# Rope rows of the odd heads: copied by ScalarE instead of transferred, in every group of the attention

## What was changed

For h = 1, ScalarE copies `RR` into the ring in every group (`rope_again`, four copies a group), and SyncE no longer issues those 28 transfers. The waits of the reader and of the writer of `RR` are counted anew. The transfers for h = 0 stay.

```diff
         def filled_from(h, r):
-            return fill_from[h] - (16 if r < BY_HAND else 0)
+            return fill_from[h] - (16 if h == 0 and r < BY_HAND else 0)
+
+        def filled(h, r, g, first_half):
+            if h:
+                return filled_from(h, r) + 32 * g + (16 if first_half else 32)
+            return filled_from(h, r) + FILLS * g + (FILLS - 16 if first_half else FILLS)
...
-                if i < RD and not (at_first(g) and i < BY_HAND):
+                if h == 0 and i < RD and not at_first(g):
                     sp.dma_start(S[0:KR, :, 2 * r + h, :].bitcast(F32), RR[:].bitcast(F32)).then_inc(s_fill[h][r], 16)
...
             def rope_upper(grp):
                 g = grp.g
                 if after(g, 1):
-                    for h in range(2):
-                        for r in range(RD):
-                            act.wait_ge(s_fill[h][r], filled_from(h, r) + FILLS * g - 16)
+                    for r in range(RD):
+                        act.wait_ge(s_fill[0][r], filled_from(0, r) + FILLS * g - 16)
...
+            def rope_again(i):
+                def stage(grp):
+                    g = grp.g
+                    if not at_first(g):
+                        act.wait_ge(s_rl, g + 1)
+                        act.wait_ge(s_st, 4 * (g * ND + i - RD) + 4)
+                        act.activation(S[0:KR, :, 2 * i + 1, :], RR[:], ACT.Copy).then_inc(s_fold, 1)
+                return stage
...
                 slots_of += [some(i, 2)] + late_on.get(i, []) + [some(i, 3), (shifts(k), lag)]
+                if i >= ND - 3:
+                    slots_of.append((rope_again(i - ND + 3), own))
+                if i == 0:
+                    slots_of.append((rope_again(3), NOW))
...
-                if b == 0 and at_first(g) and i < BY_HAND:
-                    pe.wait_ge((s_pre, s_fold)[h], 3 + i)
+                if b == 0 and h == 0 and at_first(g) and i < RD:
+                    pe.wait_ge(s_pre, 3 + i)
+                if b == 0 and h == 1 and i < RD:
+                    pe.wait_ge(s_fold, 3 + RD * g + i)
                 if b == 0:
-                    pe.wait_ge(s_fill[h][r], filled_from(h, r) + FILLS * g + (FILLS - 16 if i < RD else FILLS))
+                    pe.wait_ge(s_fill[h][r], filled(h, r, g, i < RD))
```

## The program it belongs to

```python
k_rope = _rotary_apply(c_kv @ W_k_rope, cos, sin)          # 32 columns, one for all heads
q_rope = _rotary_apply(x @ W_q_rope, cos, sin)
k = (c_kv @ W_k_up).reshape(Bb, Tt, NH, HD)                # 16 heads of 8 columns
q = (x @ W_q).reshape(Bb, Tt, NH, HD)
scores = jnp.einsum('bqhd,bkhd->bhqk', q, k)
scores = scores + jnp.einsum('bqr,bkr->bqk', q_rope, k_rope)[:, None]
scores = jnp.where(causal[None, None], -jnp.inf, scores / scale)
w = jax.nn.softmax(scores, axis=-1)
out = jnp.einsum('bhqk,bkhd->bqhd', w, v).reshape(Bb, Tt, D_MODEL) @ W_o
```

## The kernel as it stood

| quantity | value |
|---|---|
| median time, 3 runs | 900.92 us |
| profiled execution: its own time | 900.55 us |
| profiled execution: span | 898.7 us |
| PE busy over the span | 746.5 us (83%) |
| DVE busy | 606.8 us (68%) |
| ACT busy | 412.9 us (46%) |
| chain that ended last, by engine | PE 55%, DVE 22%, issue 7%, DMA 6%, ACT 5%, POOL 4% |
| mean granted TensorE clock | 0.927 |
| moved by DMA | 140.51 MB |

### One profiled run, no edit

The page is one execution under the profiler, slowest core; times in us unless marked ns, Lnnn a source line. Parts: engine busy times, 40 slices in busy tenths (PEclk is TensorE's granted clock), DMA queues, the critical chain, the costliest instruction groups (busy, mean ns, idle before and its releaser), DMA issues.

```text
span 898.7 us, 19653 instructions
## 1 busy us (share of the span) xinstructions
PE 746.5 (83%) x6313; PEld 515.4 (57%) x6313; DVE 606.8 (68%) x2073; ACT 412.9 (46%) x989; POOL 366.0 (41%) x475
## 2 busy tenths in 40 slices
PE   5888989754989935688989899999999898999980
PEld 2555666531544422466767676766677775666650
DVE  4479999854555533757778788777877774755546
ACT  4366666331111122245555555555555454445444
POOL 2245454334322135760063636354040305676660
PEclk9899999665999976689999999999999999999995
DMA  9999300000999922436674656566554502232219
GB/s 206 295 383 406 115 12 14 13 24 21 307 342 344 285 57 72 124 113 183 235 199 139 188 155 176 164 168 177 140 170 137 138 25 55 80 96 84 76 53 280
DMA packets 116512, 140.51 MB, mean 156 GB/s; under 512 B 11042, under 2 KB 75560, under 8 KB 116166
## 3 DMA queue, kind: packets, MB, share of 16 engines
q1 hardware_dynamic: 106854, 121.96, 46.1%
q0 software_dynamic: 8416, 16.86, 6.2%
q10 hardware_dynamic: 1152, 0.52, 0.2%
HBM read 72.36 MB, written 44.83 MB: 130 GB/s over the span
## 4 chain that ended last, share of the span: by engine, by line
PE 55%; DVE 22%; issue 7%; DMA 6%; ACT 5%; POOL 4%; DVEq 0%; SPq 0%; POOLq 0%; ACTq 0%
PE banks L1959 6%; PE banks L1820 6%; PE bank L1725 4%; DMA sb_S<-sb_mT 3%; PE bank L1973 3%; PE bank L1861 3%; PE bank L1593 3%; POOL sb_R L639 3%; PE bank L1846 3%; PE banks L1822 2%; DVE sb_hT L1150 2%; PE bank L1848 2%; ACT sb_gT L792 2%; DVE sb_mx L1284 2%; PE bank L1847 2%
## 5 line engine op out<-in xcount | busy, mean ns | idle before, releaser
L1284 DVE TENSOR_REDUCE sb_mx<-banks 128x3 f32<-128x384 f32 x256 | 138.9, 555 | 74.5 <-PE banks L1822 71.1
L862 ACT ACTIVATE sb_PT<-bank 128x384 f32<-128x384 f32 x256 | 122.4, 490 | 128.2 <-PE bank L1848 125.7
L1820 PE MATMUL banks<-sb_S 120*128 120x256 f32 x512 | 127.2, 331 | 11.9 <-DVE sb_mx L1284 8.3
L639 POOL DMA_INDIRECT sb_R<-slots_out,sb_gslot x96 | 97.2, 1012 | 53.7 <-issue 28.9
L1846 PE MATMUL bank<-sb_S 122*128 122x256 f32 x256 | 103.3, 404 | 7.2 <-DMA sb_S<-sb_mT 6.1
L656 POOL DMA_INDIRECT rows_in<-sb_xg,sb_srow x64 | 63.3, 989 | 93.1 <-DVEq L1376 75.7
L1820 PEld LDWEIGHTS banks<-sb_S 120*128 120x128 f32 x512 | 81.5, 200 | 26.9 <-DVE sb_mx L1284 15.3
L675 POOL DMA_INDIRECT rows_out<-sb_yd,sb_dest x71 | 69.1, 973 | 36.1 <-DVE sb_dest L1489 22.8
L1959 PE MATMUL banks<-sb_w1d,sb_xdT 128*128 x142 | 74.9, 609 | 1.7 <-ACT sb_xdT L901 1.2
L1822 PE MATMUL banks<-sb_maskq,sb_identb 128*128 128x256 bf16 x256 | 74.4, 291 | 0.0
L1848 PE MATMUL bank<-sb_maskk,sb_identb 128*128 128x256 bf16 x256 | 73.7, 288 | 0.0
(11 more groups left out here) (324 smaller groups left out, 1726.0 us busy)
## 6 DMA issues: line engine op xcount, KB each, us to landing
sb_S<-sb_RR SPq DMA_DIRECT2D x56, 384.0 KB
rows_in<-sb_zrow SPq DMA_DIRECT2D x8, 2080.0 KB, 24.1
sb_w1r<-w SPq DMA_DIRECT2D x32, 512.0 KB, 6.1
sb_w2r<-w SPq DMA_DIRECT2D x32, 512.0 KB, 7.4
sb_S<-parts SPq DMA_DIRECT2D x128, 96.0 KB
parts<-sb_qkh SPq DMA_DIRECT2D x32, 256.0 KB
sb_xd<-rows_in SPq DMA_DIRECT2D x71, 65.0 KB
parts<-sb_qkl SPq DMA_DIRECT2D x16, 256.0 KB
```

The costliest lines, as they stand in the source:

```text
L639: pool.indirect_dma_start(out=R[:, grp.par, t * K0 + k, :], out_offset=None, in_=slots_out[:, :], in_offset=bass.IndirectOffsetOnAxis(ap=g ...
L862: act.activation(PT[:, i % 2, n, :], bank[4 + n % 2][:, P:512], ACT.Exp, scale=SCORE_SCALE).then_inc(s_exp, 1)
L1284: dve.tensor_reduce(m[:, n // GB, n % GB], bank[n % GB][:].rearrange("p (c n) -> p c n", c=4)[:, 1:4, :], AX.X, ALU.max).then_inc(s_maxr, 1)
L1820: pe.matmul(bank[b][:, c * 2 * P:(c + 1) * 2 * P], SQ[0:KM, 2 * r + h, n0:n0 + P], keys, start=(c == 0), stop=False, skip_group_check=True)
```

## Timing with the edit

Change in run time: +1.6%.

The kernel after takes 913.82 us (median of 10 runs, 911.28 to 915.46), the kernel before 899.14 us in the same comparison. The ratio is 1.0161, 95% interval 1.0134 to 1.0187: the change makes the kernel slower by 14.7 us.

What follows compares the result with a forecast made beforehand. The prediction took TensorE to set the pace, not the 28 transfers. From 900.9 us it took off 4 for DMA waits and added 1 for copies: about 898 us, likeliest 897.5, range 893 to 902.

Steps and rivals of the forecast that it cites:

- What bounds the stage: Where the change acts, TensorE sets the pace: busy 43.2 of 47 us at full clock, ScalarE 25.0, DMA share 0.62.
- The gain from fewer transfers: TensorE's DMA waits, 6.1 us for the maxima's transfer and 2.5 for heads' rows: some 4 of 8.6 us come back.
- the rest: Remainder of the 8.6 us: goes to waits on VectorE's maxima and the exponentials, or belongs to the h = 0 transfers.
- The price of the copies: 28 ScalarE copies, 4.2 us more work a group, mostly hidden; those behind the norm cost some tenths, 7 times: about 1 us.
- The 0.3 us: Delay of the next duo's first exponential by a copy placed where ScalarE idled 0.72 us; TensorE has other matmuls meanwhile.
- The strongest way to a slower kernel: Copies hold up score banks' exponentials, 28 x 0.35 = 9.8 us lost less some 4: about 906 us; chance of slower 0.11.
- The range: Forecast kernel time 893 to 902 us, likeliest 897.5; chances: faster by over 0.3% 0.55, within 0.3% 0.34, slower 0.11.

## Afterwards

### Why the prediction was wrong

The main cause: TensorE needs the copy of the rope rows 1.7 us after the start of the next duo's first score matmul (a duo is the work on one pair of heads, 6 us long on average), and the change put it behind the last thing that ScalarE does in a duo. On the timeline of the change that duo began at 620.53 us, TensorE was through with all ahead of the reader at 622.24, the copy ran from 622.46 to 623.52, and the matmul that reads it started at 623.57. Such waits cost 18.9 us: with the same copies at the same places, but into a spare tile that nobody reads or waits for (the odd heads then keep the first group's rope rows), the kernel took 894.89 us instead of 913.82. With the copies into the right place, but two exponentials earlier in ScalarE's order, TensorE never waited for one, and the kernel took 895.88 us.

- **What bounds the stage** was read rightly: TensorE at full clock, 43 of 47 us busy in a group, with ScalarE at 25. It stayed so (42.5 and 27.8 of 47 us with the change); the kernel got slower because TensorE stood more, not because it had more to do.
- **The gain from fewer transfers**, forecast as some 4 us out of 8.6 us of TensorE's waits on DMA, came as forecast in size: with neither transfers nor copies (the odd heads again keep the first group's rope rows) the kernel took 895.1 us against 899.27, 4.2 us less, by the interval 2.0 to 6.5. The way there was a little different. The 8.6 us add a wait of the matmuls (6.1) to waits of the weight loads (2.5); the matmuls alone waited for the heads' rows for 0.9 us, so 7.0 us. Nearly all of that went, not half: the waits for the small transfer of the maxima fell from 6.1 to 0.6 us, and no wait for the heads' rows is left. Some of it came back as waits for VectorE's maxima, which grew from 8.3 to 11.0 us, as the prediction had said of the rest. The maxima's transfer is issued by ScalarE and the removed ones by SyncE, and they still got in each other's way. The Trainium skill's page "DMA: Bandwidth & Descriptors", section "Issuing engines are not separate DMA queues", has transfers run on the same DMA engines whichever engine starts them; these two runs agree.
- **The price of the copies** is the step that failed. The prediction asked only what a copy delays on ScalarE, the next exponential by about 0.3 us, found that harmless, and held most copies to be hidden. The 0.3 us was misread: it took the 0.72 us of idle time ahead of that exponential for room. In the kernel before, ScalarE's sequencer is issuing the maxima's transfer in that time:

```profile
615.06 0.65 ACTq L858 DMA_DIRECT2D sb_S<-sb_mT  x1
```

  The copy stands behind this issue and can't use that time; in the kernel with the spare tile the copy starts at 598.40 us and the exponential at 599.37, so it comes about 1 us later. Even so "harmless" held: these copies cost nothing that can be measured against no copies (894.89 against 895.1 us). But the prediction never asked who reads the copy and when. The edit to TensorE's order had the answer in plain sight: a new wait of the odd head's first maxima matmul for the copy. In place of "about 1 us in all" stands 18.9 us.
- **The strongest way to a slower kernel** that the prediction named, exponentials held up on the path (about 906 us), was the wrong mechanism. The copies into the spare tile hold the same exponentials up by about 1 us each, and the kernel took 894.89 us. (Its sum also took off the gain of 4 us although it let the DMA waits stay; without that it would have been about 911 us, near the measured time by luck.)
- **The range** of 893 to 902 us held neither the time nor the direction. It would have held the kernel whose copies stand two exponentials earlier: 895.88 us.

The transfers had not had this trouble, since SyncE's queue issues them as soon as the ring slot is free and its own order allows, and so not behind ScalarE's work in one order; between 370 and 746 us of the kernel before, the profile shows TensorE waiting for a slot's rows, the heads' own ones, only for 2.5 us seen from its weight loads and 0.9 us seen from its matmuls. The change moved a load that ran ahead into the order of an engine that runs beside TensorE. The Trainium skill's page "Perfetto Trace Analysis", section "Identifying Performance Opportunities", advises to find the gaps of the engine that matters, which instruction releases them, and how that one can start sooner or finish faster. This case agrees: the copy of 1.06 us was not shortened but started sooner, and the gaps of 0.63 and 1.33 us in a group went away.

### What to carry to other kernels

When work moves from a queue to an engine that executes in order, look for the first reader of what it writes and count how long before that reader the new place lets it end; whether the engine has room in sum (25 of 47 us here) says nothing on it. Then put the work into a gap in which the engine waits for the bound engine anyway, at least its own length ahead of the reader. Here the same 28 instructions made the kernel 0.4% faster at one place, 1.6% slower two exponentials (some 4 to 6 us) later, and 3.0% slower 0.3 us after that. And before idle time of an engine is counted as room, see what its sequencer does meanwhile: here 0.65 of 0.72 us were the issue of a transfer that the new work has to stand behind.

### What the runs showed that was not expected

With the copies moved from ahead of the next duo's first exponential to just behind it, 0.33 us later than in the change, the kernel took 927.38 us, and it lost more than its waits add up to. Two of its six groups (from one group to the next) took 48.9 us and four 50.4 to 50.5 us. One of each kind had the same 4.0 us of waits for the copy. In the longer one the granted clock fell behind the third of these waits (windows of that kernel):

```profile
core 0: us, PE busy (x) PEld busy (x) DVE busy (x) ACT busy (x) POOL busy (x), PEclk, DMA share, GB/s
...
579.00:582.00 3.00, 1.87 (x12) 1.18 (x10) 1.92 (x8) 2.30 (x8) 1.05 (x1) 1.00 0.14 39
582.00:585.00 3.00, 2.14 (x24) 1.54 (x24) 0.68 (x2) 1.78 (x3) 2.12 (x3) 0.95 0.27 80
585.00:590.00 5.00, 5.00 (x27) 4.06 (x26) 3.63 (x13) 2.94 (x6) 3.79 (x4) 0.69 0.23 75
590.00:595.00 5.00, 5.00 (x47) 3.77 (x46) 3.61 (x11) 2.75 (x7) 0.97 (x1) 1.00 0.55 190
```

The mean of 0.69 over 5 us lies between the two levels, 2.4 GHz (1.00) and 1.2 GHz. From 579 to 585 us TensorE was busy for 4.0 of 6 us. Such a fall costs about 1.6 us (50.5 - 48.9). The four longer groups are those whose mean clock was under 1.00 (0.93 to 0.97); they make some 6 of the 13.6 us by which it is slower than the change; the other part is 1.1 us for each of seven groups (48.9 against the 47.8 us of most groups of the change), of which longer waits explain 0.8 us (4.0 against 3.2 us in one group of each). Why the clock fell in some groups and not in the others stays open, and that the waits for the copy bring it about is not shown: the kernel before has one such fall too (a mean of 0.66 from 510 to 515 us), where no matmul waited for longer than 0.9 us.

One more: at one wait the view named VectorE's maxima from the side of TensorE's matmul (1.28 us) and the copy from the side of its weight load (1.44 us). Both were right: with the copies two exponentials earlier, where nobody waits for them, the 1.28 us are there too.
